# Another assignment of features to partitions in a recurrent spiking block, with weights loaded in one transfer

## What was changed

On partition p, chunk c used to hold feature 128 (p // 32) + 32 c + p % 32; it now holds feature 4p + c. A partition's four weight rows are then neighbours in memory, so each weight matrix loads in one transfer with 8 KB per partition, where four transfers took 2 KB pieces, and the bias loads in one transfer. The transposes, the chunk-wise normalising of the first slabs and the casts of `W_lif` read with a step of four elements. The casts of `W_lif` write contiguous columns. The second half of slab 0 was issued from ScalarE's queue and is now issued from SyncE's, between the first half and `W_lif`.

```diff
-    w_lif_rows = w_lif.rearrange("(q c i) e -> q i c e", q=Q, i=QUAD)
-    w_rec_rows = w_rec.rearrange("(q c i) e -> q i c e", q=Q, i=QUAD)
-    b_lif_rows = b_lif.rearrange("(q c i) -> q i c", q=Q, i=QUAD)
+    w_lif_rows = w_lif.rearrange("(p c) e -> p c e", c=C)
+    w_rec_rows = w_rec.rearrange("(p c) e -> p c e", c=C)
+    b_lif_rows = b_lif.rearrange("(p c) -> p c", c=C)
...
-            for h in range(Q):
-                sp.dma_start(blk_ring[0][h * QUAD:(h + 1) * QUAD, :M // 2], x_blk[0, h][:, :M // 2]).then_inc(first_loaded[0], 16)
-            for h in range(Q):
-                sp.dma_start(raw_w_lif[h * QUAD:(h + 1) * QUAD], w_lif_rows[h]).then_inc(w_lif_loaded, 16)
+            for part in range(2):
+                rows = slice(part * M // 2, (part + 1) * M // 2)
+                for h in range(Q):
+                    sp.dma_start(blk_ring[0][h * QUAD:(h + 1) * QUAD, rows],
+                                 x_blk[0, h][:, rows]).then_inc(first_loaded[part], 16)
+            sp.dma_start(raw_w_lif[:], w_lif_rows).then_inc(w_lif_loaded, 16)
             load_mem(0)
             load_blk(0, 1)
-            for h in range(Q):
-                sp.dma_start(raw_w_rec[h * QUAD:(h + 1) * QUAD], w_rec_rows[h]).then_inc(w_rec_loaded, 16)
+            sp.dma_start(raw_w_rec[:], w_rec_rows).then_inc(w_rec_loaded, 16)
...
             def w_lif_lo(e):
                 cols = slice(e * P, (e + 1) * P)
-                raw = raw_w_lif[:].rearrange("p k (q c i) -> p k q c i", q=Q, i=QUAD)[:, :, :, e, :]
-                hi, lo = (wl[:, part, :, cols].rearrange("p k (q i) -> p k q i", i=QUAD) for part in range(2))
+                raw = raw_w_lif[:].rearrange("p k (m c) -> p k c m", c=C)[:, :, e, :]
+                hi, lo = (wl[:, part, :, cols] for part in range(2))
...
             def normalise_half(q, c):
-                part = blk_ring[q % SLOTS][:, :, c * QUAD:(c + 2) * QUAD]
+                part = blk_ring[q % SLOTS][:].rearrange("p m (i c) -> p m i c", c=C)[:, :, :, c:c + 2]
...
             def normalise_chunk(c):
-                part = blk_ring[0][:, :, c * QUAD:(c + 1) * QUAD]
+                part = blk_ring[0][:].rearrange("p m (i c) -> p c m i", c=C)[:, c]
...
             def w_lif_hi(e):          # on ScalarE and on VectorE
-                raw = raw_w_lif[:].rearrange("p k (q c i) -> p k q c i", q=Q, i=QUAD)[:, :, :, e, :]
-                hi = wl[:, 0, :, e * P:(e + 1) * P].rearrange("p k (q i) -> p k q i", i=QUAD)
+                raw = raw_w_lif[:].rearrange("p k (m c) -> p k c m", c=C)[:, :, e, :]
+                hi = wl[:, 0, :, e * P:(e + 1) * P]
...
-            for h in range(Q):
-                act.dma_start(blk_ring[0][h * QUAD:(h + 1) * QUAD, M // 2:], x_blk[0, h][:, M // 2:]).then_inc(first_loaded[1], 16)
-            for h in range(Q):
-                act.dma_start(b_lif_col[h * QUAD:(h + 1) * QUAD], b_lif_rows[h],
-                              allow_slow_non_contiguous=True).then_inc(b_lif_loaded, 16)
+            act.dma_start(b_lif_col[:], b_lif_rows).then_inc(b_lif_loaded, 16)
...
             def transpose_chunks(b, q, c):
-                chunks = blk_ring[q % SLOTS][:, :, c * QUAD:(c + 2) * QUAD].rearrange("p m (c i) -> p c m i", c=2)
+                chunks = blk_ring[q % SLOTS][:].rearrange("p m (i c) -> p c m i", c=C)[:, c:c + 2]
...
             def transpose_chunk(q, c):
-                chunk = blk_ring[q][:, :, c * QUAD:(c + 1) * QUAD]
+                chunk = blk_ring[q][:].rearrange("p m (i c) -> p c m i", c=C)[:, c]
...
             def transpose_mem(g):
-                blocked = nat_ring[g][:].rearrange("p j d -> p (j d)").rearrange("p (m f) -> p m f", m=M)
+                blocked = nat_ring[g][:].rearrange("p j d -> p (j d)").rearrange("p (m i c) -> p c m i", m=M, c=C)
                 for c in range(C):
-                    nc.vector.transpose(state[g][:, c, :], blocked[:, :, c * QUAD:(c + 1) * QUAD]).then_inc(mem_transposed, 1)
+                    nc.vector.transpose(state[g][:, c, :], blocked[:, c]).then_inc(mem_transposed, 1)
```

More of the change, by code:

```diff
@@ L424, in normalise_chunk @@
                 act.wait_ge(shift_ready, 1)
-                part = blk_ring[0][:, :, c * QUAD:(c + 1) * QUAD]
+                part = blk_ring[0][:].rearrange("p m (i c) -> p c m i", c=C)[:, c]
                 nc.scalar.activation(part, part, ACT.Identity, bias=shift[:, 0:1], scale=rstd[:, 0:1]).then_inc(first_xn_ready, 1)
             def w_lif_hi(e):
-                raw = raw_w_lif[:].rearrange("p k (q c i) -> p k q c i", q=Q, i=QUAD)[:, :, :, e, :]
-                hi = wl[:, 0, :, e * P:(e + 1) * P].rearrange("p k (q i) -> p k q i", i=QUAD)
+                raw = raw_w_lif[:].rearrange("p k (m c) -> p k c m", c=C)[:, :, e, :]
+                hi = wl[:, 0, :, e * P:(e + 1) * P]
                 nc.scalar.activation(hi, raw, ACT.Copy).then_inc(wl_late_hi_ready, 1)
             def w_rec_hi(k):
-                act.wait_ge(w_rec_loaded, 16 * Q)
+                act.wait_ge(w_rec_loaded, 16)
                 nc.scalar.activation(wr[:, 0, k, :], raw_w_rec[:, k, :], ACT.Copy).then_inc(wr_hi_ready, 1)
@@ L492, in _ @@
             hi_chunk(0, 3)
-            act.wait_ge(w_lif_loaded, 16 * Q)
+            act.wait_ge(w_lif_loaded, 16)
             for e in range(2, C):
                 w_lif_hi(e)
-            act.wait_ge(b_lif_loaded, 16 * Q)
+            act.wait_ge(b_lif_loaded, 16)
             first_state(0)
@@ L696, in _ @@
             first_statistics()
-            dve.wait_ge(w_lif_loaded, 16 * Q)
+            dve.wait_ge(w_lif_loaded, 16)
             for e in range(2):
```

## What the kernel has to compute

```python
def _gn(v, G=4, eps=1e-5):              # v is x: mean and variance over (2, 256, 512)
    g = v.reshape(B_, G, C_ // G, H_, W_)
    return ((g - mean(g)) / sqrt(var(g) + eps)).reshape(v.shape)

inp = einsum('tbnd,de->tbne', x, W_lif) + b_lif      # x here is _gn(x)
def step(mem, i_t):
    mem = mem + (i_t - mem) / TAU                    # TAU = 2
    sp = _spike(mem - VTH)                           # VTH = 1; the value is mem > VTH
    mem = mem * (1.0 - sp)
    return (mem, sp)
_, sp_seq = scan(step, tr_mx, inp)
g = x * (1.0 - sp_seq)
return x_input + einsum('tbnd,dp->tbnp', g, W_rec) + b_rec
```

## Where the time went without the edit

| | |
|---|---|
| median of 3 runs (lowest to highest) | 2814.9 us (2813.43 to 2815.11) |
| the profiled execution's own time, and its span | 2814.72 us, 2812.8 us |
| TensorE matmul busy | 2803.2 us, 100% of the span |
| VectorE busy | 2286.7 us, 81% |
| ScalarE busy | 1445.8 us, 51% |
| GpSimd busy | 902.8 us, 32% |
| granted TensorE clock, mean | 0.999 of full speed |
| DMA | 425.48 MB, mean 151 GB/s |

### Its profile

How to read it: one execution, slowest core, us unless ns; L and a number is a source line. 1 busy time by engine, 2 the same in 40 slices (tenths; PEclk the granted TensorE clock), 3 DMA queues, 4 the chain that set the end, 5 groups by cost and what they waited for, 6 DMA issues and landing times.

```text
span 2812.8 us, 37523 instructions
## 1 busy us (share of the span) xinstructions
PE 2803.2 (100%) x12356; PEld 2315.5 (82%) x12356; DVE 2286.7 (81%) x2332; ACT 1445.8 (51%) x1915; POOL 902.8 (32%) x660
## 2 busy tenths in 40 slices
PE   9999999999999999999999999999999999999999
PEld 6888888888888888888888888888888888888887
DVE  7988888788888888888878888888888887888885
ACT  6655455554555455545555455545554555545541
POOL 3523323233133232332323313323233232331331
PEclk9999999999999999999999999999999999999999
DMA  9776677666666667667666676666765666667651
GB/s 220 188 171 156 140 156 153 157 140 144 165 150 147 141 157 154 154 140 157 154 155 140 145 159 156 146 141 159 152 153 140 159 152 155 140 146 162 155 128 62
DMA packets 450523, 425.48 MB, mean 151 GB/s; under 512 B 32576, under 2 KB 318272, under 8 KB 450496
## 3 DMA queue, kind: packets, MB, share of 16 engines
q1 hardware_dynamic: 448832, 424.60, 66.4%
q10 hardware_dynamic: 1664, 0.53, 0.1%
HBM read 290.72 MB, written 134.34 MB: 151 GB/s over the span
## 4 chain that ended last, share of the span: by engine, by line
PE 98%; SPq 1%; DMA 0%; DVE 0%; issue 0%; POOL 0%; ACT 0%; DVEq 0%; ACTq 0%; POOLq 0%
PE r_ps L852 16%; PE r_ps L854 16%; PE r_ps L853 16%; PE y_ps L794 16%; PE y_ps L795 16%; PE y_ps L796 16%; SPq L187 1%; DMA nat_ring<-in_x_dram 0%; SPq L242 0%; POOL nat_ring L304 0%; SPq L252 0%; SPq L248 0%; SPq L246 0%; DVE nat_ring L661 0%; DVE xT_ps L593 0%
## 5 line engine op out<-in xcount | busy, mean ns | idle before, releaser
L304 POOL TENSOR_TENSOR nat_ring<-nat_ring,b_rec_bc 128x512 f32<-128x512 f32 x512 | 833.8, 1666 | 27.4 <-DMA nat_ring<-in_x_dram 27.4
L794 PE MATMUL y_ps<-xT,wl 128*128 128x512 f32 x2048 | 798.1, 390 | 1.1 <-DVE xT L623 0.6
L796 PE MATMUL y_ps<-xT,wl 128*128 128x512 f32 x2048 | 796.8, 389 | 0.0
L795 PE MATMUL y_ps<-xT,wl 128*128 128x512 f32 x2048 | 796.8, 389 | 0.0
L852 PE MATMUL r_ps<-wr,gated 128*128 128x512 f32 x2040 | 793.9, 389 | 0.3 <-DVE nat_ring L661 0.3
L854 PE MATMUL r_ps<-wr,gated 128*128 128x512 f32 x2040 | 793.6, 389 | 0.0
L853 PE MATMUL r_ps<-wr,gated 128*128 128x512 f32 x2040 | 793.6, 389 | 0.0
L358 ACT ACTIVATE xT<-xT_ps 128x1024 fp32r<-128x1024 f32 x252 | 259.2, 1029 | 914.5 <-DVE xT_ps L593 914.5
L648 DVE SCALAR_TENSOR_TENSOR gated<-state,xT 128x1024 fp32r<-128x1024 f32 x512 | 662.9, 1295 | 17.5
L295 POOL TENSOR_TENSOR rstd<-var_eps,minus_half 128x2 f32<-128x2 f32 (+1 forms) x67 | 48.1, 718 | 1810.0 <-ACT unused_stat L396 1765.6
L646 DVE TENSOR_TENSOR state<-y_ps,state 128x512 f32<-128x512 f32 x512 | 348.7, 681 | 306.8 <-PE y_ps L796 306.6
(11 more groups left out here) (61 smaller groups left out, 1045.6 us busy)
## 6 DMA issues: line engine op xcount, KB each, us to landing
nat_ring<-in_x_dram SPq DMA_DIRECT2D x128, 1024.0 KB, 8.8
blk_ring<-in_x_dram SPq DMA_DIRECT2D x508, 256.0 KB, 5.9
out_dram<-nat_ring SPq DMA_DIRECT2D x127, 1024.0 KB, 4.4
sums_all<-sums_dram SPq DMA_DIRECT2D x60, 128.0 KB, 5.2
squares_all<-squares_dram SPq DMA_DIRECT2D x60, 128.0 KB, 5.5
nat_ring<-in_L_conv_tr_mx_dram SPq DMA_DIRECT2D x16, 256.0 KB, 10.1
state<-in_L_conv_W_lif_dram SPq DMA_DIRECT2D x4, 256.0 KB, 8.2
state<-in_L_conv_W_rec_dram SPq DMA_DIRECT2D x4, 256.0 KB, 8.1
```

The costliest lines, as they stand in the source:

```text
L304: nc.gpsimd.tensor_tensor(rows, rows, b_rec_bc[:], ALU.add).then_inc(residual_ready, 1)
L794: nc.tensor.matmul(y_ps[e % 2][:], wl[:, 1, k, cols], hi[:, k, :], start=k == 0, stop=False)
L795: nc.tensor.matmul(y_ps[e % 2][:], wl[:, 0, k, cols], lo[:, k, :], start=False, stop=False)
L796: return nc.tensor.matmul(y_ps[e % 2][:], wl[:, 0, k, cols], hi[:, k, :], start=False, stop=k == C - 1)
```

## A guess before measuring

The prediction took TensorE to bound the kernel, with only the opening able to move: 2814.9 + 0.5 (slab 0's second half) + 0.6 (strided normalising and transpose) = 2816 us, 8 times in 10 between 2813 and 2820.

## Measured

Change in run time: +0.45%.

The changed kernel takes 2826.83 us, median of 5 runs (2826.14 to 2828.62), against 2814.39 us for the kernel before (5 runs): ratio 1.0045, 95% interval 1.0034 to 1.0057, that is 12.4 us slower. The execution profiled after took 2826.34 us, with a span of 2824.5.

A forecast was written before the change was run, and what follows sets the result against it.

The forecast's parts named there:

- TensorE bounds the steady part: In mid-run, about one slab: TensorE is busy for all 22.0 us of 22.0, VectorE for 17.6.
- dearer transposes fit into VectorE's idle time there: Per slab in mid-run: VectorE has 4.4 us idle, so two transposes at double the price, 2.5 us more, still fit.
- a tripled price in every slab: Strided transposes taking three times as long: 5.0 us more per slab against 4.4 idle, at least 80 us in all, 2895 us.
- the time can move only before the first real matmul: Only the opening, before the first real matmul at 17.42 us, can change the time; middles of 0.5 and 0.6 us more.
- cost about the same: Two block transposes per slab, 1255 ns each, expected to cost about the same when reading elements 16 bytes apart.
- the first matmul: Opening: 0 to 1 us lost on slab 0's second half, 0.3 to 1 us more for strided normalising and transpose.
- up to 1 us later: Opening: slab 0's second half, issued about 1.9 us later behind the first on one queue, loses between 0 and 1 us.
- at about the same time: Opening: the weights' four issues (1.9 us) become one, so the weights are in place at about the same time.

## Afterwards

### Why the prediction was wrong

**What decided the time.** The change reads the slabs and the start state with a step of four elements when it transposes them, and VectorE's transposes became 1.6 times as long (2004 ns for 1255, 1072 for 677). In the opening, where VectorE also transposes the start state and was busy 90% of the time (76.9 of 85.0 us), its work grew by 11.2 us and TensorE waited for it, 10.8 us from 16 us on, where it had been 1.4. With the strided reads alone, on the old loads, the kernel lost 13.3 us (ratio 1.0047); with the new loads alone it lost nothing (1.000); with the opening's transposes and normalising put back and the loop left strided it was at 1.0005 (0.9 us). So nearly all of the loss of 12.4 us comes from the strided reads in the opening. With the state's transposes alone put back 5.5 us of it went; the slabs' transposes and ScalarE's normalising were put back together (8.1 us), and how these two divide was not tried.

**Right: TensorE bounds the steady part, and dearer transposes fit into VectorE's idle time there.** The prediction compared 4.4 us of idle per slab with 2.5 us for a doubled price. The price was 2 x 0.75 = 1.5 us per slab, and from 200 to 2700 us TensorE was busy 2500 of 2500 us before and after. The strongest way to a slower time that it named, a tripled price in every slab, did not happen. (Its sum was a little off too: 0.6 us in 126 slabs is 76 us, which makes 2890 and not 2895.)

**Wrong: that the time can move only before the first real matmul.** This is the step that failed. At the first real matmul the changed kernel was 1.06 us late, at the end 12.4 by the medians, and most of the difference built up behind that matmul in the opening (10.74 us late at 113 us). The 4.4 us of idle time were read from one stretch in mid-run and taken for the whole kernel. In the opening VectorE had 85.0 - 76.9 = 8.1 us of idle time over some four slabs, 2 us each, much of it spent waiting for others and so not free to use. Dearer transposes there were on the path: 16 of the state (+ 6.3 us), 8 of a single chunk (+ 3.0 us) and the first 6 of two chunks (+ 4.6 us) make 13.9 us of VectorE time, against a loss of 12.4. (VectorE's busy time grew by less, 11.2 us, since part of these stand ahead of the first real matmul and the 16 gating passes became shorter, 23.1 us to 20.7, with nothing changed in them.) These transposes stand in the list of groups by line and shape of the kernel before; the prediction had no term for them. The busy time of the opening by stretch would have shown that they had no room.

**Wrong: "cost about the same" for the strided transpose.** The Trainium skill, page SBUF — State Buffer, section Door 1: The DMA port swizzle, says that each access that crosses to a new 16-byte line pays a penalty. The trace agrees in direction: 1255 ns became 2004 where each element read lies 16 bytes from the last. No run here used another step, so the trace doesn't show whether the line is the cause.

**Right by luck: the first matmul.** Forecast about 1.1 us later, measured 1.06 (18.48 for 17.42). Its parts were off: the statistics ended 1.85 us earlier instead of up to 1 us later, and the strided normalising and transposes and the casts of `W_lif`, 1.47 us later and not at about the same time, took that back. Nor is the figure firm: with the same loads and reads and a longer warm-up `W_lif` was cast 1.42 us earlier and the first matmul came at 17.15 us. With the loads alone changed it came 0.50 us earlier than before.

**Not what decided it: the pause and the slow clock.** In the changed kernel TensorE stood still for 3.72 us ahead of the first product and ran the first 12 matmuls at a granted clock of 0.51, which made about 2.3 us of lag. Another 6.8 us came behind 33 us, at a granted clock of 1.00, with TensorE waiting for VectorE (6.0 us, 0.9 before). With only the state's transposes and the casts of `W_lif` left strided in the opening the clock held throughout, and 4.3 us were lost. With 14 more warm-up matmuls (on dummy data, ahead of the first product) the first products ran at full clock, and the time was 2827.17 us, no better. But that run doesn't clear the slow clock of its 2.3 us: TensorE then waited 2.32 us for VectorE's state update, ran the next nine matmuls at 0.51, and VectorE waited for those.

**Open.** How the loss divides between the state's reads (5.5 us by a run with them alone put back) and the slabs' (8.1) is known only to some 2.8 us either way. What the slow clock adds by itself, up to 2.3 us, is open too. About 1 us of lag builds up after 113 us: 0.1 right behind the opening, 0.3 up to 2700 us and 0.55 in the last slabs. With the new loads and only the loop's reads and the casts of `W_lif` strided 0.8 us builds up in that part of the run, with the new loads alone nothing, so the loop's strided reads seem to cost that little; it was not followed further.

### What to carry to other kernels

Idle time of an engine is read in the stretch where the work will be added: an engine with 4.4 us to spare per slab in mid-run had 2 us in the opening, much of it spent waiting, and what was lost there was not made up behind it, where the bounding engine was full. A layout that turns several loads into one by making on-chip reads strided moves the cost to the engine that reads, so price the reads by engine first; here the loads gained nothing that reached the end (ratio 1.000 with them alone).

### What the runs showed of the hardware

- Reading float32 with a step of 16 bytes, by engine, mean ns before and after for the same number of elements: VectorE transposes 1255 to 2004 and 677 to 1072; VectorE's cast of `W_lif` 423 to 606; ScalarE's cast 622 to 1154, although it writes contiguously; ScalarE's normalising of a chunk in place 809 to 1319; GpSimd's subtraction 1282 to 1628. Pieces of two neighbouring elements cost ScalarE little: 1236 to 1320 for half a slab.
- With the slab's halves issued one behind the other on one queue, statistics could start on the first at 5.01 us and on the second at 7.49; with two queues at once they could start on the first only at 8.16, and went on to the second without a further wait.
- With `W_lif` in one transfer, issued at 4.6 us, its cast began at 14.73, 14.11 and 13.31 us in the profiled executions of three kernels that load alike (the changed one, the one with the loads alone, the one with the longer warm-up).
- The loop's transposes gained 184 us between 110 and 2790 us (308.6 to 492.9). VectorE's busy total gained less (164 us in the whole run), because the resets of the state became shorter (1496 to 1250 ns) while the gating passes became a little longer (1289 to 1351 ns), with nothing changed in either. Why was not tried.
